# A unit's softmax maxima turned by one 128x64 transpose instead of eight 128x8 ones

### What does this kernel compute?

```python
def attn(x, W_attn, b_attn, W_proj, b_proj):        # x: (8, 1024, 256), 16 heads of 16
    qkv = einsum('btc,cd->btd', x, W_attn) + b_attn
    q, k, v = split(qkv, 3, axis=2)                 # -> (B, 16, T, 16)
    q, k = rope(q), rope(k)
    att = einsum('bhqd,bhkd->bhqk', q, k) / sqrt(16)
    att = softmax(where(causal, att, -inf), axis=-1)
    y = einsum('bhqk,bhkd->bhqd', att, v)
    return einsum('btc,cd->btd', merge(y), W_proj) + b_proj

def ffn(x, w_gate, w_up, w_down):                   # int weights / 127, hidden 768
    return (silu(x @ wg.T) * (x @ wu.T)) @ wd.T

xn = layernorm(x)
out = x + attn(xn, ...) * silu(ffn(xn, ...))
```

### Which lines change?

`mx_p` is laid out as [side, part, head, tile] instead of [tile, head, part], so that one transpose gives 64 rows of 128 columns. `mT` is 64 x 128 instead of 8 x 1024. Each of the four transfers of a unit takes 16 partitions of 128 elements into one row of `q_st` (both heads of the side), where before it took two partitions of 1024 elements into two rows.

```diff
-        mx_p = sb("mx_p", [P, TT, GH, 2], fp16)
-        mT = sb("mT", [2 * GH, T], fp16)
+        mx_p = sb("mx_p", [P, 2, 2, 2, TT], fp16)
+        mT = sb("mT", [2 * GH * TT, P], fp16)
...
-        def rows_of_maxima(eng, g, heads):
-            for jj in heads:
-                row = SIDE * (jj // 2) + MAXROW
-                eng.dma_start(q_st[row:row + 2, g, jj % 2, :], mT[2 * jj:2 * jj + 2, :]).then_inc(mrow_in[g], 16)
+        def rows_of_maxima(eng, g, sides):
+            for a in sides:
+                for part in range(2):
+                    row = SIDE * a + MAXROW + part
+                    first = 2 * TT * (2 * a + part)
+                    eng.dma_start(q_st[row:row + 1, g, :, :].rearrange("o p (t n) -> o (p t) n", t=TT),
+                                  mT[first:first + 2 * TT, :]).then_inc(mrow_in[g], 16)
...
-                    for tt in range(TT):
-                        mm = nc.tensor.transpose(dst[0:2 * GH, :].bitcast(fp16)[:, tt * P:(tt + 1) * P],
-                                                 mx_p[:, tt, :, :].rearrange("p j a -> p (j a)"), ident16[:, :])
-                    mm.then_inc(ready, 1)
+                    nc.tensor.transpose(dst[0:2 * GH * TT, :].bitcast(fp16)[:, 0:P],
+                                        mx_p[:, :, :, :, :].rearrange("p a s j t -> p (a s j t)"), ident16[:, :])\
+                        .then_inc(ready, 1)
...
-                    nc.scalar.activation(mT[:, :], src[0:2 * GH, :].bitcast(fp16), ACT.Copy)\
+                    nc.scalar.activation(mT[:, :], src[0:2 * GH * TT, :].bitcast(fp16)[:, 0:P], ACT.Copy)\
...
-                m_t = m.rearrange("p a j t -> p t (a j)")
-                nc.vector.tensor_scalar(mx_p[:, :, :, 0], m_t, -1.0 / M_UNIT, None, ALU.mult).then_inc(mp_chain, 1)
+                nc.vector.tensor_scalar(mx_p[:, :, 0, :, :], m, -1.0 / M_UNIT, None, ALU.mult).then_inc(mp_chain, 1)
...
-                nc.vector.scalar_tensor_tensor(out=mx_p[:, :, :, 1], in0=m_t, scalar=-1.0 / M_UNIT,
-                                               in1=mx_p[:, :, :, 0], op0=ALU.mult,
+                nc.vector.scalar_tensor_tensor(out=mx_p[:, :, 1, :, :], in0=m, scalar=-1.0 / M_UNIT,
+                                               in1=mx_p[:, :, 0, :, :], op0=ALU.mult,
                                                op1=ALU.subtract).then_inc(mp_chain, 1)
```

More of the change, by code:

```diff
@@ L642, in store_maxima @@
                 wait_done(sp, kind, i, ("MT", g))
-                rows_of_maxima(sp, g, range(GH))
+                rows_of_maxima(sp, g, range(2))
             def lasting_rows(g0, g1, done):
@@ L721, in prologue @@
                 stand(sp, sp_stand)
-                rows_of_maxima(sp, 0, (0, 1))
+                rows_of_maxima(sp, 0, (0,))
                 for buf in range(2):
@@ L1153, in prologue @@
                 stand(act, act_stand)
-                rows_of_maxima(act, 0, (2, 3))
+                rows_of_maxima(act, 0, (1,))
                 act.wait_ge(sub_done, len(SUBS))
```

### What did one profiled run look like?

How to read it: one execution, slowest core, us unless ns; L and a number is a source line. 1 busy time by engine, 2 the same in 40 slices (tenths; PEclk the granted TensorE clock), 3 DMA queues, 4 the chain that set the end, 5 groups by cost and what they waited for, 6 DMA issues and landing times.

```text
span 1246.7 us, 28514 instructions
## 1 busy us (share of the span) xinstructions
PE 1180.0 (95%) x10044; PEld 507.0 (41%) x10044; DVE 1062.2 (85%) x3250; ACT 934.1 (75%) x1736; POOL 692.0 (56%) x858
## 2 busy tenths in 40 slices
PE   3789999999999999999999999999999999999986
PEld 2223334434344443444344343444434443443433
DVE  6789988898888988899889888889888998889832
ACT  4457777787877878778777878778787787778674
POOL 3537443494636936187454946369371874546472
PEclk9989999999999999999999999999999999999999
DMA  6140020301122030400213011320304002121101
GB/s 171 54 130 2 2 87 36 102 27 64 41 85 71 27 94 27 120 19 27 86 45 102 27 62 43 95 60 28 94 28 120 19 27 86 44 69 33 38 1 52
DMA packets 55923, 73.10 MB, mean 59 GB/s; under 512 B 8382, under 2 KB 34372, under 8 KB 55780
## 3 DMA queue, kind: packets, MB, share of 16 engines
q1 hardware_dynamic: 55768, 71.27, 18.9%
q10 hardware_dynamic: 12, 0.01, 0.0%
HBM read 44.96 MB, written 25.17 MB: 56 GB/s over the span
## 4 chain that ended last, share of the span: by engine, by line
PE 61%; DVE 18%; POOL 8%; ACT 7%; issue 5%; SPq 1%; DMA 1%; POOLq 0%; DVEq 0%; ACTq 0%
PE ring L838 28%; PE acc L829 13%; PE st L778 9%; PE ring L805 6%; DVE ring L1198 5%; DVE mx_a L1202 4%; ACT pexp L1037 2%; PE ring L911 2%; POOL hf L1526 2%; DVE ln L1233 1%; DVE ga L1266 1%; PE ring L947 1%; POOL hT L1535 1%; ACT yT L1044 1%; DVE ynT L1279 1%
## 5 line engine op out<-in xcount | busy, mean ns | idle before, releaser
L1037 ACT ACTIVATE pexp<-st 128x512 f32<-128x512 f32 x1152 | 623.3, 598 | 124.1 <-PE st L778 121.0
L1198 DVE CUSTOM_DVE_ANT_0 ring<-ring,tri 128x512 f32<-128x512 f32 (+3 forms) x1024 | 470.3, 523 | 29.3 <-PE ring L805 28.9
L1496 POOL TENSOR_SCALAR_AFFINE_SELECT pexp<-pexp 128x512 f32<-128x512 f32 x256 | 157.9, 635 | 407.1 <-ACT pexp L1037 407.1
L1202 DVE TENSOR_REDUCE mx_a<-ring 128x1 f32<-128x512 f32 x512 | 328.4, 684 | 17.1 <-PE ring L805 14.6
L829 PE MATMUL acc<-pexp,v_pad 128*17 128x512 f32 (+3 forms) x3072 | 303.7, 490 | 3.0 <-POOL pexp L1496 0.9
L805 PE MATMUL ring<-k_st,q_st 56*128 56x512 f16 (+4 forms) x1536 | 243.9, 326 | 14.9 <-POOL k_st L1617 3.7
L778 PE MATMUL st<-q_st,k_st 58*128 58x512 f16 (+3 forms) x1536 | 234.4, 331 | 6.3 <-ACT pexp L1037 3.8
L778 PEld LDWEIGHTS st<-q_st,k_st 58*128 58x128 f16 x1536 | 62.2, 93 | 267.8 <-ACT pexp L1037 172.1
L1526 POOL TENSOR_TENSOR hf<-ga,ups 128x512 f32<-128x512 f32 x96 | 122.4, 1275 | 40.6 <-issue 40.3
L829 PEld LDWEIGHTS acc<-pexp,v_pad 128*17 128x17 f32 x3072 | 61.3, 96 | 136.8 <-issue 121.2
L1535 POOL TENSOR_TENSOR hT<-hf,hT 128x512 f16<-128x512 f32 x96 | 111.2, 1158 | 3.4
(11 more groups left out here) (150 smaller groups left out, 1532.6 us busy)
## 6 DMA issues: line engine op xcount, KB each, us to landing
parts_scratch<-parts SPq DMA_DIRECT2D x32, 512.0 KB, 3.0
q_st<-parts_scratch SPq DMA_DIRECT2D x186, 64.0 KB, 2.2
k_st<-parts_scratch SPq DMA_DIRECT2D x186, 64.0 KB, 2.2
xo<-in_x SPq DMA_DIRECT2D x32, 256.0 KB, 3.0
out<-xo SPq DMA_DIRECT2D x32, 256.0 KB, 2.2
xn<-in_x SPq DMA_DIRECT2D x7, 1024.0 KB, 5.8
q_st<-mT SPq DMA_DIRECT2D x126, 4.0 KB
xn<-in_x SPq DMA_DIRECT2D x2, 512.0 KB, 6.0
```

The costliest lines, as they stand in the source:

```text
L1037: nc.scalar.activation(pexp[:, GH * (n % NSET) + j, :], st[:, (GH * n + j) % NST, :], ACT.Exp, scale=1.0 / (QK_SCALE * np.sqrt(D))).then_i ...
L1198: top_ = nc.vector.tensor_tensor_reduce(out=src, in0=src, in1=tri[:, CH - w:CH], scale=1.0, scalar=NEG, op0=ALU.add, op1=ALU.max, accum_ou ...
L1202: top_ = nc.vector.reduce_max(dst, src, AX.X)
L1496: nc.gpsimd.affine_select(out=t, in_=t, compare_op=ALU.is_ge, fill=0.0, base=0, pattern=[[0, GH], [1, P]], channel_multiplier=-1).then_inc ...
```

### How fast was the old version?

| | before |
|---|---|
| median of 3 runs | 1252.62 us (1247.04 to 1253.52) |
| the profiled execution's own time | 1248.4 us |
| its span in the profile | 1246.7 us |
| TensorE matmul busy | 1180.0 us (95%) |
| VectorE busy | 1062.2 us (85%) |
| ScalarE busy | 934.1 us (75%) |
| GpSimd busy | 692.0 us (56%) |
| chain that ended last | TensorE 61%, VectorE 18%, GpSimd 8%, ScalarE 7%, issue 5% |
| granted TensorE clock, mean | 0.992 |

### Faster or slower?

The kernel needs nearly the same time, 0.49% less.

| | before | after |
|---|---|---|
| median | 1250.77 us (10 runs, 1247.04 to 1253.52) | 1244.08 us (10 runs, 1243.42 to 1246.00) |
| ratio | | 0.9951, 95% interval 0.9936 to 0.9965 |
| span in the profile | 1246.7 us | 1241.7 us |
| TensorE busy | 1180.0 us | 1172.8 us |
| ScalarE busy | 934.1 us | 912.0 us |

The kernel became 0.5% faster, 4 to 8 us by the interval. The forecast was 11 us.

A forecast was written before the change was run, and what follows sets the result against it. The prediction took TensorE to set the pace in the steady part. From 1252.6 us it took off 11 us, 9.5 us for the transposes and 1.5 us from ScalarE, giving 1241.6 us, between 1233 and 1250 us.

The forecast's parts named there:

- TensorE sets the pace, and the transposes stand in its chain: Steady part: TensorE busy 137.96 of 140 us; a unit's eight transposes take 0.54 us between a product and the next scores.
- 0.43 us per unit, 13.8 us in all: TensorE's transposes: one left of eight, 0.54 less 0.11 us saved in each of 32 units, at most 13.8 us.
- 9.5 us of it arrive: Of the transposes' 13.8 us, 9.5 us shorten the kernel; other engines absorb the rest near the ends of batches.
- The discount: Cut from 13.8 to 9.5 us on the transposes' saving, as only 61% of the whole span's chain is TensorE.
- ScalarE gives 1 to 2 us: ScalarE's copy of transposed maxima falls from 1.00 to about 0.27 us, 23 us in all, counted as 1 to 2 us.
- The strongest way to the other side, transfers that land late: Small pieces delay a unit's first scores, say 0.7 us in 31 units: 11 us more, 1263 us; slower had chance 0.06.

### Why was the prediction right in sign and range, and wrong in size?

The predicted time was 1241.6 us, between 1233 and 1250 us. The measured medians are 1250.77 us before and 1244.08 us after (ratio 0.9951, 0.9936 to 0.9965). The chance of 0.70 stood on more than 0.5% faster, and the ratio lies right at that line. The forecast time came out nearer than the forecast gain: the sum started from 1252.6 us, the median of three runs, and that of ten is 1.9 us lower.

The main cause is the time of the seven transposes on TensorE, and it counts in one place of four: in a middle batch, of 36 slots, a unit's transposes stand in slots 7, 16, 25 and 34, and only slot 25 keeps its gain. With one transpose kept and the copy made long again, the kernel still took 1244.24 us (ratio 0.9954). With seven transposes put back and the copy left short, it took 1250.27 us (ratio 1.0002).

- **TensorE sets the pace, and the transposes stand in its chain.** Right for one unit in four of a middle batch, where the whole 0.37 us stayed. It is wrong for the unit of slot 7: the weight loads behind its transposes already waited 0.23 us for VectorE to free a bank, and the stretch up to the next values took 1.24 us with eight transposes and with one.
- **0.43 us per unit, 13.8 us in all.** A little high. The eight took 0.54 us, the one takes 0.17 us, so 0.37 us and at most 11.8 us. The single transpose was taken at 0.11 us; the seven further ones add 53 ns each ((0.54 - 0.17) / 7). The Trainium skill, "TensorE: Matmul & The Clock Gate", section "Wait — 56ns, not 53.3ns?", has 55.6 ns from start to start for matmuls of 128 columns at the higher clock level; by it seven would be 0.39 us, an estimate, and the trace's 0.37 us agrees. The same page of the Trainium skill, section "Back-to-back issue gap", has about 81 ns for a stream of pairs of a weight load and such a matmul. The trace does not agree with that for these eight, whose weights have 8 columns: it has 53 ns.
- **9.5 us of it arrive.** This is the step that failed. By the traces about 2.9 us arrived: 0.31 us in the prologue (with the copy's share), 2.30 us in seven batch periods (0.35 us in each middle one, where 4 x 0.37 = 1.5 us were freed), and 0.33 us in the last batch, whose length with one transpose and a long copy was 138.24 us against 138.57 us before. The discount had been taken from the chain's share of TensorE, 61%. But the chain tells who is last today; it doesn't tell how close the next engine is.
- **Who takes the rest.** Mostly VectorE, by the waits: it frees the banks of `ring` at the same times as before. It takes all of slot 7's 0.37 us, 0.22 us of slot 16's and, with two waits, nearly all of slot 34's. This is read from the traces, and no run made VectorE lighter. GpSimd takes about 0.1 us: with two of its normalisations cut in both kernels, slot 18 kept 0.10 us where it had kept nothing, and a middle batch gained 0.48 us in place of 0.35 us.
- **ScalarE gives 1 to 2 us.** The size was right: with the copy made long again the last batch took 1.5 us more. The reason was not the one given. The short copy does bring 0.22 us in slots 9 to 11 of every middle batch, more than the 0.1 us counted, but in slot 12 the values wait for GpSimd's mask and it is gone. With GpSimd's additions of the bias cut in both kernels it lasted, and a middle batch gained 0.63 us in place of 0.35 us. Only the last batch keeps such gains; there the chain before ran twice for 1.00 us through the copy.
- **The strongest way to the other side, transfers that land late.** It did not come. They landed 1.7 us after issue at the median.

By the traces the change is worth 4.5 us up to the last slot; the ratio says 4 to 8 us. The time up to the first exponential lay between 76.6 and 82.7 us in eight profiles. In the two shortest and the longest of these the mean granted clock of the first 70 us was 1.00, 1.00 and 0.90. How much of the medians' difference comes from there is not shown.

### What carries over to other kernels?

Before a saving on the busiest engine is multiplied by its count, look in each place for the next engine that arrives, and for a wait that already stands behind the saving: a chain's share by engine says who is last now, not by how much. Lining up two traces slot by slot shows in which place a gain is made and in which it is lost, to a few hundredths of a microsecond, where whole runs scatter by several us. When a change has two halves, undo each alone before a gain is given to one of them: the first gain in every batch looked like the first transpose's and was the copy's. An engine off the chain must not be made lighter blindly either: with 1.05 us taken from each of GpSimd's additions of the bias (1.27 to 0.22 us), a middle batch became 1.5 us longer.

### What did the runs show of the hardware?

A tiny VectorE instruction can be held for as long as a GpSimd instruction lasts. A split of 128x32 elements took 0.19 us (one input) or 0.21 us (two inputs) alone, and 1.13 and 1.20 us beside GpSimd's operations on two tensors. Both times it ended some 50 ns after the GpSimd instruction that had begun before it (719.22 + 1.13 = 720.35 us, where GpSimd's 719.14 + 1.16 is 720.30 us). The Trainium skill, "SBUF — State Buffer", section "Who interferes with whom", says that a VectorE instruction in a two-port mode waits for the whole of a GpSimd instruction that has begun first, and one with two inputs in SBUF does so if the GpSimd instruction reads SBUF. The trace agrees for GpSimd's two-tensor operations with the split of two inputs; the mode of the split with one input is not shown. It doesn't for the normalisation of 128x256, which reads SBUF too: a split with two inputs that began inside it (716.49 us, within 715.86 to 717.09 us) took 0.21 us.

A unit's four transfers of sixteen pieces of 256 B, each into one partition, landed in 1.7 us at the median and 3.4 us at most, and TensorE waited for one of them once, for 0.9 us, in both kernels alike.
